# The experts' products and transposes as pairs of 64 rows

### What does this kernel compute?

```python
E, TOP_K = 8, 2                    # D = 192, F = 768, float32
logits = einsum('gsd,de->gse', xg, w_router)
probs = softmax(logits)
gate, idx = top_k(probs, TOP_K)
...
expert_in = einsum('gsec,gsd->egcd', dispatch, xg)
h = relu(einsum('egcd,edf->egcf', expert_in, wi))     # K = 192
expert_out = einsum('egcf,efd->egcd', h, wo)          # K = 768
out = einsum('gsec,egcd->gsd', combine, expert_out)
return out.reshape(B, T, D)
```

### What was edited?

Each product of the expert part is made of two of 64 rows, one on the lower and one on the upper half of the partitions, of different tiles and PSUM banks. The low x low product of the last 64 features is gone: their weights now stand as high and low beside each other for three inner tiles in the lower and three in the upper half. Tiles are opened, handed from one half to the other and closed in a fixed order, with waits on the half that has been made. The six inner tiles use six banks, of which one is also an output bank and two are also those of the transposes.

```diff
-        self.raw = sb("raw_rest", [128, F])
+        self.raw = sb("raw_rest", [128, F // 2])
         self.rest_in = sem("raw_rest_in")
         self.all_in = sem("expert_weights_in")
         self.rest_hi = sem("wi_rest_hi_ready")
@@ -900,16 +900,18 @@
                      self.wo_dram[e].rearrange("(f p) d -> p f d", p=128)).then_inc(self.all_in, 16)
         wait(sp, self.rest_lo, e)
         for half in range(2):
-            sp.dma_start(self.raw[64 * half:64 * half + 64, :], self.wi_dram[e, 128:192, :]).then_inc(self.rest_in, 16)
+            sp.dma_start(self.raw[64 * half:64 * half + 64, :], self.wi_dram[e, 128:192, half * F // 2:(half + 1) * F // 2]) \
+                .then_inc(self.rest_in, 16)
 
     def high_rest(self, act, e):
         act.wait_ge(self.rest_in, 32 * (e + 1))
-        act.activation(self.rest[:, e * F:(e + 1) * F], self.raw[:], ACT.Copy).then_inc(self.rest_hi, 1)
+        act.activation(self.rest[:, e * F:e * F + F // 2], self.raw[:], ACT.Copy).then_inc(self.rest_hi, 1)
 
     def low_rest(self, dve, e):
         dve.wait_ge(self.rest_hi, e + 1)
-        lower = self.rest[64:128, e * F:(e + 1) * F]
-        dve.tensor_tensor(lower, self.raw[64:128, :], lower.bitcast(F32), ALU.subtract).then_inc(self.rest_lo, 1)
+        high = self.rest[:, e * F:e * F + F // 2]
+        dve.tensor_tensor(self.rest[:, e * F + F // 2:(e + 1) * F], self.raw[:], high.bitcast(F32), ALU.subtract) \
+            .then_inc(self.rest_lo, 1)
 
 
 class BlockLists:
@@ -1354,13 +1356,12 @@
     xrest = [sb(f"xrest_{p}", [128, TB], F32R) for p in ("hi", "lo")]
     hid = [sb(f"hid_{p}", [128, FT, TB], F32R) for p in ("hi", "lo")]
     wmain = [sb(f"wmain_{p}", [128, 2, F], F32R) for p in ("hi", "lo")]
-    wrest = sb("wrest", [128, 2, F], F32R)
+    wrest = sb("wrest", [128, 2, 2, FT // 2, 128], F32R)
     wout = sb("wout", [128, 2, FT, 2, D], F32R)
     yrow = sb("yrow", [128, 2, J, D])
 
-    ps_x = psum("ps_xT", [128, 2, 512])
-    ps_h = psum("ps_hid", [128, 3, 512])
-    ps_y = psum("ps_y", [128, J, 512])
+    banks = psum("ps_banks", [128, 8, 512])
+    ps_x, ps_y = banks[:, 0:2, :], banks[:, 5:8, :]
 
     tab_in = [sem(f"table_in_{i}") for i in range(NTAB)]
     x_in = [sem(f"xrow_in_{i}") for i in range(3)]
@@ -1375,18 +1376,33 @@
     h_mm = sem("hidden_made")
     h_hi = sem("hidden_hi_ready")
     h_lo = sem("hidden_lo_ready")
+    h_turned = sem("hidden_first_halves_made")
     y_mm = sem("y_made")
+    y_turned = sem("y_first_halves_made")
     y_half = sem("y_first_half_gated")
     y_ready = sem("y_ready")
     added = sem("added_to_out")
     block = ctx.enter_context(nc.Block())
+
+    LOWER, UPPER = slice(0, 64), slice(64, 128)
+    TILE_BANK = (0, 1, 2, 7, 3, 4)
+    TILE_AT = (0, 1, 3, 2, 4, 5)
+
+    def by_half(x, b):
+
+        return x[:, 0:128 * parts(b)].rearrange("p (j h c) -> p h j c", h=2, c=64)
+
+    def transposed(part, b):
+
+        at = part * 64 * J
+        return ps_x[:, :, at:at + 64 * parts(b)].rearrange("p h (j c) -> p h j c", c=64)
 
     @block.sync
     def _(sp):
         def rest(b):
             at = sp.value_load(lists.wi_at[b:b + 1, 0:1], min_val=0, max_val=(E - 1) * F)
             wait(sp, h_mm, FT * (b - 1))
-            sp.dma_start(wrest[:, b % 2, :].bitcast(F32), w.rest[:, bass.ds(at, F)].bitcast(F32)).then_inc(wrest_in[b % 2], 16)
+            sp.dma_start(wrest[:, b % 2].rearrange("p i t c -> p (i t c)").bitcast(F32), w.rest[:, bass.ds(at, F)].bitcast(F32)).then_inc(wrest_in[b % 2], 16)
 
         for b in range(NB):
             row = sp.value_load(lists.row[b:b + 1, 0:1], min_val=0, max_val=E * ECAP)
@@ -1432,8 +1448,8 @@
     def _(act):
         def high_x(b):
             act.wait_ge(x_tr, b + 1)
-            act.activation(xmain[0][:, 0:128 * parts(b)], ps_x[:, 0, 0:128 * parts(b)], ACT.Copy)
-            act.activation(xrest[0][:, 0:128 * parts(b)], ps_x[:, 1, 0:128 * parts(b)], ACT.Copy).then_inc(x_hi, 1)
+            act.activation(by_half(xmain[0], b), transposed(0, b), ACT.Copy)
+            act.activation(by_half(xrest[0], b), transposed(1, b), ACT.Copy).then_inc(x_hi, 1)
 
         def high_wi(b):
             at = act.value_load(lists.wi_at[b:b + 1, 0:1], min_val=0, max_val=(E - 1) * F)
@@ -1454,7 +1470,7 @@
             wait(act, y_mm, before(b))
             for f in range(FT):
                 act.wait_ge(h_mm, FT * b + f + 1)
-                act.activation(hid[0][:, f, 0:slots], ps_h[:, f % 3, 0:slots], ACT.Relu).then_inc(h_hi, 1)
+                act.activation(hid[0][:, f, 0:slots], banks[:, TILE_BANK[f], 0:slots], ACT.Relu).then_inc(h_hi, 1)
             if b + 1 < NB:
                 high_wi(b + 1)
                 high_x(b + 1)
@@ -1468,9 +1484,8 @@
     def _(dve):
         def low_x(b):
             dve.wait_ge(x_hi, b + 1)
-            slots = slice(0, 128 * parts(b))
-            dve.tensor_tensor(xmain[1][:, slots], ps_x[:, 0, slots], xmain[0][:, slots].bitcast(F32), ALU.subtract)
-            dve.tensor_tensor(xrest[1][:, slots], ps_x[:, 1, slots], xrest[0][:, slots].bitcast(F32), ALU.subtract) \
+            dve.tensor_tensor(by_half(xmain[1], b), transposed(0, b), by_half(xmain[0], b).bitcast(F32), ALU.subtract)
+            dve.tensor_tensor(by_half(xrest[1], b), transposed(1, b), by_half(xrest[0], b).bitcast(F32), ALU.subtract) \
                 .then_inc(x_lo, 1)
 
         def low_wi(b):
@@ -1492,7 +1507,7 @@
             slots = slice(0, 128 * parts(b))
             for f in range(FT):
                 dve.wait_ge(h_hi, FT * b + f + 1)
-                dve.scalar_tensor_tensor(hid[1][:, f, slots], ps_h[:, f % 3, slots], 0.0, hid[0][:, f, slots].bitcast(F32),
+                dve.scalar_tensor_tensor(hid[1][:, f, slots], banks[:, TILE_BANK[f], slots], 0.0, hid[0][:, f, slots].bitcast(F32),
                                          ALU.max, ALU.subtract).then_inc(h_lo, 1)
             if b + 1 < NB:
                 low_wi(b + 1)
@@ -1511,40 +1526,100 @@
         def transpose_x(b):
             pe.wait_ge(x_in[b % 3], gathered(b))
             wait(pe, x_lo, b)
+            if b:
+                pe.wait_ge(h_lo, FT * (b - 1) + 2)
             for j in range(parts(b)):
                 for part in range(2):
-                    ins = pe.transpose(ps_x[:, part, j * 128:(j + 1) * 128],
-                                       xrow[:, b % 3, j, part * 128:(part + 1) * 128], ident[:])
+                    at = part * 64 * J + j * 64
+                    for half, rows in ((1, UPPER), (0, LOWER)):
+                        ins = pe.transpose(ps_x[:, half, at:at + 64], xrow[rows, b % 3, j, part * 128:(part + 1) * 128],
+                                           ident[rows, rows])
             ins.then_inc(x_tr, 1)
+
+        def main_terms(b, f, rows):
+            cols = slice(TILE_AT[f] * 128, (TILE_AT[f] + 1) * 128)
+            return [(wmain[a][rows, b % 2, cols], xmain[c][rows, 0:128 * parts(b)]) for a, c in PASSES]
+
+        def rest_terms(b, f, rows):
+            return [(wrest[rows, b % 2, a, TILE_AT[f] % 3, :], xrest[c][rows, 0:128 * parts(b)]) for a, c in PASSES]
+
+        def inner(b, upper, lower):
+            both = (upper[0], upper[2:], upper[1](b, upper[0], UPPER)), (lower[0], lower[2:], lower[1](b, lower[0], LOWER))
+            for n in range(3):
+                for tile, events, terms in both:
+                    ins = pe.matmul(banks[:, TILE_BANK[tile], 0:128 * parts(b)], terms[n][0], terms[n][1],
+                                    start=("start" in events and n == 0), stop=("stop" in events and n == 2))
+                    if "turn" in events and n == 2:
+                        ins.then_inc(h_turned, 1)
+                    if "stop" in events and n == 2:
+                        ins.then_inc(h_mm, 1)
+
+        def output_turns(b):
+            if parts(b) == 3:
+                lower = [(1, 0, 3), (2, 0, 6), (0, 0, 6), (1, 3, 6)]
+            else:
+                lower = [(1, 0, 6), (0, 0, 6)]
+            upper = [(j, 0, FT) for j in range(parts(b))]
+            return [[(j, f) for j, first, end in runs for f in range(first, end)] for runs in (lower, upper)]
+
+        def first_product(b, n, which, lower, upper):
+            j = (lower, upper)[which][n][0]
+            return all(run[i][0] != j for run in (lower, upper) for i in range(n))
+
+        def last_product(b, n, which, lower, upper):
+            j = (lower, upper)[which][n][0]
+            return all(run[i][0] != j for run in (lower, upper) for i in range(n + 1, len(lower)))
+
+        def turns_before(b):
+            return sum({3: 4, 2: 2}[parts(i)] for i in range(b))
 
         transpose_x(0)
         for b in range(NB):
-            slots = slice(0, 128 * parts(b))
             pe.wait_ge(wi_lo, b + 1)
             pe.wait_ge(wrest_in[b % 2], 16 * (b // 2 + 1))
             pe.wait_ge(x_lo, b + 1)
-            for f in range(FT):
-                wait(pe, h_lo, FT * b + f - 2)
-                cols = slice(f * 128, (f + 1) * 128)
```

(55 more changed lines are left out.)

### What does the profiler show before the change?

How to read it: one execution, slowest core, us unless ns; L and a number is a source line. 1 busy time by engine, 2 the same in 40 slices (tenths; PEclk the granted TensorE clock), 3 DMA queues, 4 the chain that set the end, 5 groups by cost and what they waited for, 6 DMA issues and landing times.

```text
span 1508.9 us, 30790 instructions
## 1 busy us (share of the span) xinstructions
PE 1429.7 (95%) x9210; PEld 1384.9 (92%) x9210; DVE 1094.0 (73%) x3131; ACT 958.4 (64%) x2137; POOL 1116.4 (74%) x899
## 2 busy tenths in 40 slices
PE   7999999899991599999999999999999999999997
PEld 6899889799981599999999999999999999999997
DVE  3699999789887476666767676666767666676775
ACT  2688888688872366656666665656666565666674
POOL 3137777677776488888878878778888887887784
PEclk8999999899995699999999999999999999999999
DMA  3447877355533254544445454544445454444453
GB/s 85 123 118 131 167 133 126 74 96 94 98 79 68 77 107 94 106 98 100 100 94 107 96 104 98 103 98 95 105 95 107 96 105 97 97 102 97 96 115 58
DMA packets 170917, 152.39 MB, mean 101 GB/s; under 512 B 56434, under 2 KB 147569, under 8 KB 170754
## 3 DMA queue, kind: packets, MB, share of 16 engines
q0 software_dynamic: 58816, 61.98, 24.9%
q1 hardware_dynamic: 111682, 88.44, 23.1%
q10 hardware_dynamic: 256, 0.02, 0.0%
HBM read 55.98 MB, written 57.80 MB: 75 GB/s over the span
## 4 chain that ended last, share of the span: by engine, by line
PE 65%; DVE 0%; DMA 0%; issue 0%; POOL 0%; SPq 0%; ACT 0%; DVEq 0%; ACTq 0%; POOLq 0%
PE ps_hid L1532 31%; PE ps_y L1543 21%; PE ps_y L1545 9%; PE ps_xT L1516 4%; POOL out L1426 0%; DMA xrow<-normalized_tokens,tab 0%; DMA tab<-slot_table 0%; DVE wout L1485 0%; DVE yrow L1503 0%; SPq L1392 0%; ACT wmain_hi L1441 0%; DVE xrest_lo L1473 0%; DVE wmain_lo L1479 0%; SPq L1389 0%; DVE xmain_lo L1472 0%
## 5 line engine op out<-in xcount | busy, mean ns | idle before, releaser
L1426 POOL DMA_INDIRECT out<-yrow,tab x269 | 427.6, 1590 | 122.7 <-issue 95.1
L1543 PE MATMUL ps_y<-wout,hid_hi 128*128 128x384 f32 x1614 | 472.2, 363 | 0.0
L1413 POOL DMA_INDIRECT xrow<-normalized_tokens,tab x269 | 374.1, 1391 | 94.5 <-issue 80.6
L1495 DVE SCALAR_TENSOR_TENSOR hid_lo<-ps_hid,hid_hi 128x384 fp32r<-128x384 f32 (+1 forms) x558 | 302.8, 544 | 186.6 <-ACT hid_hi L1457 186.5
L1545 PE MATMUL ps_y<-wout,hid_lo 128*128 128x192 f32 x1614 | 404.2, 250 | 0.0
L1457 ACT ACTIVATE hid_hi<-ps_hid 128x384 fp32r<-128x384 f32 (+1 forms) x558 | 268.2, 481 | 214.0 <-PE ps_hid L1532 214.0
L1545 PEld LDWEIGHTS ps_y<-wout,hid_lo 128*128 128x128 f32 x1614 | 308.4, 191 | 0.0
L1543 PEld LDWEIGHTS ps_y<-wout,hid_hi 128*128 128x128 f32 x1614 | 303.2, 188 | 0.0
L1108 POOL DMA_INDIRECT slot_table<-entry,idx x224 | 224.1, 1001 | 69.7 <-issue 67.1
L1465 ACT ACTIVATE yrow<-ps_y,tab 128x192 f32<-128x192 f32 x269 | 113.4, 422 | 149.2 <-PE ps_y L1545 147.8
L1532 PE MATMUL ps_hid<-xmain_hi,wmain_hi 128*128 128x384 f32 (+1 forms) x558 | 187.4, 336 | 2.4 <-DVE xrest_lo L1473 2.1
(11 more groups left out here) (303 smaller groups left out, 2672.2 us busy)
## 6 DMA issues: line engine op xcount, KB each, us to landing
wrest<-wi_rest_all SPq DMA_DIRECT2D x93, 384.0 KB
out<-h SPq DMA_DIRECT2D x64, 192.0 KB, 4.6
normalized_tokens<-xn SPq DMA_DIRECT2D x64, 192.0 KB
p<-in_x SPq DMA_DIRECT2D x127, 64.0 KB
wo_all<-in_L_ffn_wo SPq DMA_DIRECT2D x8, 576.0 KB
xrow<-normalized_tokens,tab POOLq DMA_INDIRECT x269, 3.2
out<-yrow,tab POOLq DMA_INDIRECT x269
normalized_tokens<-xn SPq DMA_DIRECT2D x64, 64.0 KB
```

The source lines that it names most:

```text
L1413: pool.indirect_dma_start(xrow[:, b % 3, j, :], None, xs_dram, bass.IndirectOffsetOnAxis(ap=tab[:, b % NTAB, j, 0:1].bitcast(I32), axis=0) ...
L1426: pool.indirect_dma_start(out, bass.IndirectOffsetOnAxis(ap=tab[:, b % NTAB, j, 0:1].bitcast(I32), axis=0), yrow[:, b % 2, j, :], None, bo ...
L1495: dve.scalar_tensor_tensor(hid[1][:, f, slots], ps_h[:, f % 3, slots], 0.0, hid[0][:, f, slots].bitcast(F32), ALU.max, ALU.subtract).then_ ...
L1543: pe.matmul(ps_y[:, j, 0:2 * D], slots_f[0], wout[:, b % 2, f, :, :].rearrange("p h d -> p (h d)"), start=(f == 0), stop=False)
```

### How fast was the old version?

| | |
|---|---|
| median of 3 runs | 1509.06 us (1507.71 to 1511.09) |
| profiled execution | 1511.53 us, span 1508.9 us |
| PE busy | 1429.7 us (95%) |
| PE weight loads (PEld) | 1384.9 us (92%) |
| POOL / DVE / ACT busy | 1116.4 (74%) / 1094.0 (73%) / 958.4 us (64%) |
| granted TensorE clock, mean | 0.971 |
| chain that ended last | PE 65%: L1532 31%, L1543 21%, L1545 9%, L1516 4% |

### What was expected?

The tensor engine was taken to bound the expert part. Inner products save 83 x 0.52 + 10 x 0.4 = 47 us, so 1509 - 47 = 1462, plus 4 us for offset and waits: 1466 us, range 1450 to 1590.

### Did it help?

The edit saved 4.0% of the run time.

The kernel takes 1449.06 us after the change (median of 4 runs, 1448.23 to 1450.83) against 1508.81 us before in the same series (1507.71 to 1511.09): the ratio is 0.960, with a 95% interval of 0.9588 to 0.9613, or 59.7 us less. The profiled execution has a span of 1447.8 us at a mean granted clock of 0.973, so the clock is not what changed (0.971 before).

What follows compares the result with a forecast made beforehand.

Steps and rivals of the forecast that it cites:

- The inner products: Expert part: 27 pairs of halves replace 30 full products, saving 0.52 us per big block, about 0.4 per small, 47 us.
- Loads one after the other: Expert part: the halves' weight loads go in sequence, an inner pair takes 0.22 us, near 1850 us; slower had chance 0.29.
- The transposes: Expert part, six per block at about 0.57 us: their count in pairs stays, so no change was expected.
- The allowance: Added to the whole time: 4 us for the small offset between halves of a pair and a few new waits.
- The other engines: Beside TensorE in the expert part: at 60 to 80 per cent they allow the gain; GpSimd nearest, about half a microsecond slack.
- the new wait for the evacuated outputs before the fourth inner tile: Twelve pairs, 2.1 us, into a block: two copies and an addition of 0.42 us each fit before it.

### Why was the prediction right in its direction and too small?

The kernel went from 1508.8 to 1449.1 us, 59.7 us less, where 43 us less had been forecast (1466 us, in a range from 1450). The main cause is that the expert part, where TensorE is the limit, has less work in two of its three stages. In a block of three parts, of which there are 83, the inner products went from 5.23 to 4.73 us, the transposes from 0.57 to 0.34 us and the output products from 5.18 to 5.24 us: 0.67 us a block, 55.6 us in all. The gain is kept because all three stages are made of half products, so that no time is lost in going from one form to the other.

**The inner products: right.** The prediction had two halves and their weight loads running at once, so that 27 pairs replace 30 full products and 0.52 us a block is saved; 0.50 was measured. The direct test is the dropped low x low product: with it made again, still as halves, the kernel took 1496.2 us, 47.1 us more, and an inner stage took up to 5.27 us.

**Loads one after the other: this did not happen.** That was the strongest way to the other side, at about 1850 us. In the trace after, the loads of the two halves begin together and take 0.20 us, where one full load took 0.19, and an output step of four half products takes 0.28 to 0.29 us as before, but for the first and the sixth.

**The transposes: the step that failed.** The prediction counted instructions in pairs (six before, six after) and put the change of the transposes at nothing. A pair of halves moves 64 columns where a full transpose moved 128, and the stage fell from 0.57 to 0.34 us: 0.23 us a block, 19 us over the 83 large blocks, about the size of the whole error of 17 us. With the transposes alone of 128 rows again the kernel took 1498.6 us, 49.6 us more; part of that is the changes of form below. That it is the columns is argued from the shapes: no run changed them alone, and the cost fell to 0.6 and not to half. For the inner and output products the number of columns is the same in both forms, so there counting pairs was enough.

**The allowance: too small, and covered by the transposes.** The prediction added 4 us for an offset between the halves and for new waits. The offset between the halves stays at about 0.03 us or less. The outputs lost 0.06 us in a large block (5 us) and 0.27 us in a small one (3 us), and both are read as waits. In a large block the sixth output step waits for VectorE to make the low part of the last inner tile, which is done 1.41 us after the first output product, where it was 0.71 us before the change: the last inner tiles are now closed together, and the shorter transposes give VectorE less time. In the four kernels where it was done by 1.28 us or earlier the step was as short as the others; in the four where it came at 1.41 us it took about 0.34 us. In a small block the seventh output step waits for TensorE's own sixth.

**The start of the expert part: not foreseen, and open.** The first inner product started 4.1 us earlier than before, with shorter preparing of the weights (514 and 551 ns for one expert instead of 836 and 955). With that work added again the kernel took 1454.4 us, with an interval that overlaps the one without, and of the 4.8 us that its profiled execution was longer only 1.5 lay ahead of the first inner product. So the preparing is not shown to be the reason. Added up, the transposes of all blocks (21 us) and the earlier start (4 us), less what the inner products (1 us) and the outputs (4 us) fell short of the forecast, give 20 us against an error of 17; the rest was not followed.

**What the prediction did not see at all: the price of changing form.** It credited the inner products with the gain by themselves and took the halved transposes and outputs for neutral. With the inner products alone as halves the kernel took 1490.7 us, a gain of 18.7 us where the sum had 47. With only the transposes full again it took 1498.6 us, with only the outputs full 1472.6 us. In all three the block is 0.33 to 0.36 us longer than the sum of its stages. The trace with full transposes shows where: the first weight load after a change of form no longer runs under the products before it. It began at 805.21 us together with its transpose, after 0.25 us without a load; with halved transposes the same load begins 0.17 us ahead of its product. So of the 49.6 us that the halved transposes bring, about 21 are their own shorter stage and about 28 the two changes of form, less the wait for VectorE that they bring with them. The halved outputs bring 23.5 us though their own steps are no shorter. This price did not move the forecast, since the change as made has no change of form in the loop; that it has none was not a choice of the prediction, which was lucky there.

**The other engines: right for the large blocks, but for one wait.** The trace after lists no wait of TensorE's products between 520 and 1400 us, and the new wait for the evacuated outputs before the fourth inner tile costs nothing there. VectorE, which was not expected to matter, costs the 0.06 us above.

### What carries over to other kernels?

When products are split into row halves, split everything that TensorE does in that loop, or pay about a third of a microsecond for each pair of changes between full and half rows; judge a part of such a change with its neighbours in the same form. Count a stage by its moving columns too and not by its instructions alone: a transpose in halves moves half the columns. Where the last 64 of 192 rows cost two full products though they need only three half ones, halves of different output tiles can share a step, and five full products become four and a half. When the order of closing tiles changes, look at which engine makes the last of them ready for the next stage.

### What did the runs show of the hardware?

- Two products of 64 rows on different halves run at once at the price of one of 128 rows (333 and 336 ns, 0.174 us apart), and so do their weight loads.
- Each half works through its own products: with three of one half in front of three of the other in the program the time stayed at 1450.9 us, and the fourth started with the first (both at 807.37 us). It had been expected to cost 140 us.
- Two changes between 128-row and 64-row products in a block cost 0.33 to 0.36 us, at three different pairs of borders (three kernels, blocks of 10.84, 10.58 and 10.81 us). The first weight load after the change from inner products to transposes started with its product and not 0.17 us ahead of it.
- Six float32 transposes of 128 rows and 128 columns took 0.57 us and six pairs of 64 rows and 64 columns 0.34 us.
- A weight load that the program lets start only with VectorE's result began 0.05 us after the end of that instruction (812.98 and 813.03 us).
